# The order in which waits are written, and the place of activation table loads, in a graph network on eight cores

**Profiler page.** How to read it: one execution, slowest core, us unless ns; L and a number is a source line. 1 busy time by engine, 2 the same in 40 slices (tenths; PEclk the granted TensorE clock), 3 DMA queues, 4 the chain that set the end, 5 groups by cost and what they waited for, 6 DMA issues and landing times.

```text
span 176.2 us, 3616 instructions; the slowest of 8 cores (171.1 to 176.2 us)
## 1 busy us (share of the span) xinstructions
PE 166.6 (95%) x1250; PEld 116.7 (66%) x1250; DVE 139.4 (79%) x424; ACT 122.1 (69%) x219; POOL 100.7 (57%) x107
## 2 busy tenths in 40 slices
PE   7999996999989999999999999997999999999993
PEld 7988985985544545544545545543664689999993
DVE  0637579949998977997769769999899999995632
ACT  2053949478959998587777767539977979679540
POOL 1203538528994597958588597254574925427500
PEclk9999997599999999999999999999999999999999
DMA  4989820000021312114441714030211000010003
GB/s 87 219 97 321 240 77 0 0 4 2 10 49 29 61 37 60 35 29 98 50 89 30 91 32 89 0 61 4 60 30 32 4 0 2 4 60 0 36 27 119
DMA packets 20593, 10.01 MB, mean 57 GB/s; under 512 B 17888, under 2 KB 18400, under 8 KB 20576
## 3 DMA queue, kind: packets, MB, share of 16 engines
q1 hardware_dynamic: 20576, 9.78, 25.6%
HBM read 4.54 MB, written 1.05 MB: 32 GB/s over the span
## 4 chain that ended last, share of the span: by engine, by line
PE 49%; DVE 20%; ACT 11%; SPq 7%; DMA 6%; issue 5%; POOL 1%; DVEq 0%
DMA x<-x_in 6%; DVE rgate L461 3%; PE ps_R L844 3%; PE ps_R L846 3%; PE ps_R L845 3%; ACT rows L618 3%; PE ps_Z L844 3%; PE ps_Z L846 2%; PE ps_Z L845 2%; DVE state L480 2%; PE ps_Z L766 2%; PE ps_T L766 2%; SPq L212 2%; SPq L215 2%; DVE agg_lo L455 2%
## 5 line engine op out<-in xcount | busy, mean ns | idle before, releaser
L269 POOL TENSOR_TENSOR norm_rstd<-norm_var,minus_half 128x4 f32<-128x4 f32 (+1 forms) x18 | 17.9, 993 | 36.9 <-DVE norm_var L357 22.9
L300 POOL TENSOR_TENSOR kept<-zgate,state 128x512 f32<-128x512 f32 x20 | 26.0, 1298 | 11.1 <-ACT zgate L681 11.1
L295 POOL TENSOR_TENSOR state_lo<-state,state_hi 128x512 f16<-128x512 f32 x20 | 23.3, 1167 | 11.6 <-ACT state_hi L666 9.8
L618 ACT ACTIVATE rows<-x,norm_shift,norm_rstd 128x128 f32<-128x128 f32 x48 | 19.8, 482 | 10.3 <-POOL norm_shift L272 10.2
L345 DVE BATCH_NORM_STATS2 norm_stats<-x 128x6 f32<-128x128 f32 x64 | 14.1, 280 | 9.4 <-DMA x<-x_in 9.1
L675 ACT ACTIVATE rgate<-ps_R,brz,gscale 128x512 f32<-128x512 f32 x20 | 15.5, 773 | 5.1 <-PE ps_R L846 4.8
L461 DVE SCALAR_TENSOR_TENSOR rgate<-ps_H,bhn,rgate 128x512 f32<-128x512 f32 x20 | 14.9, 744 | 4.3 <-ACT rgate L675 3.3
L681 ACT ACTIVATE zgate<-ps_Z,brz,gscale 128x512 f32<-128x512 f32 x20 | 15.4, 772 | 2.6 <-PE ps_Z L846 2.5
L670 ACT ACTIVATE agg_hi<-ps_Q 128x512 f16<-128x512 f32 x20 | 11.9, 593 | 6.2 <-PE ps_Q L865 6.1
L455 DVE TENSOR_TENSOR agg_lo<-ps_Q,agg_hi 128x512 f16<-128x512 f32 x20 | 13.7, 685 | 1.1 <-ACT agg_hi L670 0.9
L864 PE MATMUL ps_Q<-pattern,node_hi 128*128 128x128 f16 x80 | 11.1, 219 | 0.4 <-issue 0.2
(11 more groups left out here) (299 smaller groups left out, 493.1 us busy)
## 6 DMA issues: line engine op xcount, KB each, us to landing
x<-x_in SPq DMA_DIRECT2D x4, 256.0 KB, 9.8
adjT<-adjT_in SPq DMA_DIRECT2D x4, 256.0 KB, 10.1
adj<-adj_in SPq DMA_DIRECT2D x4, 256.0 KB, 10.5
out<-hid SPq DMA_DIRECT2D x3, 256.0 KB, 2.5
fold_pack<-fold_in SPq DMA_DIRECT2D x1, 512.0 KB, 6.4
late_pack<-late_in SPq DMA_DIRECT2D x1, 448.0 KB, 10.1
node_hi<-state_hi SPq DMA_TRANSPOSE x16, 2.4
node_lo<-state_lo SPq DMA_TRANSPOSE x16, 2.5
```

Source lines behind the costliest of these rows:

```text
L269: nc.gpsimd.tensor_tensor(at(n.rstd, part), at(n.var, part), at(minus_half, part), ALU.pow)\
L295: nc.gpsimd.tensor_tensor(state_lo[g][:], state[g][:], state_hi[g][:], ALU.subtract).then_inc(state_ready, 1)
L300: nc.gpsimd.tensor_tensor(kept[g][:], zgate[g][:], state[g][:], ALU.mult).then_inc(kept_done, 1)
L618: last = nc.scalar.activation(of(rows, b), of(x, b), ACT.Relu, bias=n.shift[:, b:b + 1], scale=n.rstd[:, b:b + 1])
```

**Starting point.**

| what | before |
|---|---|
| median of 3 runs | 175.05 us (174.3 to 175.36) |
| span of the profiled execution, slowest core (core 0) | 176.2 us |
| spans of the other seven cores | 171.1 to 173.2 us |
| mean granted TensorE clock, core 0 and core 1 | 0.979 and 1.000 |
| TensorE busy | 166.6 us (95%), 1250 matmuls |
| VectorE busy | 139.4 us (79%), 424 instructions |
| ScalarE busy | 122.1 us (69%), 219 instructions |
| GpSimd busy | 100.7 us (57%), 107 instructions |
| instructions in all | 3616 |

**Reference program.**

```python
def reference(x, adj, nodemask, ...):
    # L0: mean over neighbours, one product, bias, relu
    adj_norm = adj / (sum(adj, -1) + 1e-8)
    y0 = relu(concat(h, adj_norm @ h) @ L0_weight + L0_bias)
    # L1: five steps of a gated recurrent unit on the pattern of adj
    A = (adj != 0)
    for l in range(5):
        agg = A^T @ (h @ weight[l])
        r = sigmoid(i_r + h_r); z = sigmoid(i_z + h_z)   # i_* from agg, h_* from h
        n = tanh(i_n + r * h_n)
        h = (1 - z) * n + z * h
    # L2: layer norm, then the scaled Laplacian L of the graph
    y2 = softplus(xn @ W_self + (L @ xn) @ W_neigh)
    # L3: sum over neighbours, then two dense layers
    y3 = relu(((1 + eps) * h + adj @ h) @ W1 + b1) @ W2 + b2
    h = relu(layernorm(x)); x = x + y      # around each layer
```

**Change tried.** In 28 functions the `wait_ge` calls ahead of an instruction are put in another order, so that the result that is expected last is waited for last. `take` is a wait like the others and is moved in the same way. In the gates and in softplus, `functions(table)`, which issues a table load when the table differs from the one at hand, stands ahead of the wait and not behind it. The set of waits, the instructions, their operands and the order of the work on each engine stay the same. The diff is shown for one function of each kind; `gather`, `leave`, `factors`, `statistics_of_rows` and `finish` on VectorE, `gate_z` on ScalarE, and `l0_products`, `state_r`, `state_z`, `message_z`, `lap_turn`, `l2_turn`, `l2_products`, `mix` and `hide1` on TensorE are changed in the same way.

```diff
...
             def reset(k):
                 r = rgate[STEP_GROUP[k]]
+                dve.wait_ge(h_ready, k + 1)
                 dve.wait_ge(r_done, k + 1)
-                dve.wait_ge(h_ready, k + 1)
                 nc.vector.scalar_tensor_tensor(r[:], psH[:], bhn[:], r[:], ALU.add, ALU.mult).then_inc(reset_done, 1)

             def candidate(k):
 
                 ps = bank_of["message_n"][k]
+                dve.wait_ge(i_ready, k + 1)
                 dve.wait_ge(reset_done, k + 1)
-                dve.wait_ge(i_ready, k + 1)
                 nc.vector.tensor_tensor(ps[:], ps[:], rgate[STEP_GROUP[k]][:], ALU.add).then_inc(pre_done, 1)

             def update(k):
                 g, ps = STEP_GROUP[k], bank_of["message_n"][k]
+                dve.wait_ge(kept_done, k + 1)
                 dve.wait_ge(new_part, k + 1)
-                dve.wait_ge(kept_done, k + 1)
                 nc.vector.scalar_tensor_tensor(state[g][:], ps[:], -SH, kept[g][:], ALU.mult, ALU.add).then_inc(state_new, 1)

...
             def gate_r(k):
+                functions(GATE_TABLE)
                 act.wait_ge(r_ready, k + 1)
-                functions(GATE_TABLE)
                 nc.scalar.activation(rgate[STEP_GROUP[k]][:], psR[:], ACT.Sigmoid, bias=brz[:, 0:1], scale=gscale[:])\
                   .then_inc(r_done, 1)

...
             def gate_n(k):
                 ps = bank_of["message_n"][k]
+                functions(GATE_TABLE)
                 act.wait_ge(pre_done, k + 1)
-                functions(GATE_TABLE)
                 nc.scalar.activation(ps[:], ps[:], ACT.Tanh, bias=bih[:, 2:3], scale=gscale[:]).then_inc(n_done, 1)

             def softplus(p):
 
                 here = seats(bank_of["l2_sum"][p], PIECES[p])
+                functions(SOFT_TABLE)
                 act.wait_ge(l2_summed, p + 1)
-                functions(SOFT_TABLE)
                 nc.scalar.activation(here, here, ACT.Softplus).then_inc(soft_done, 1)

             def l0_turn(g):
                 ps = bank_of["l0_turn"][g]
-                pe.wait_ge(norm0.rows_ready, g + 1)
                 if g == 0:
                     pe.wait_ge(ident_ready, 1)
                 take(ps, l0_rowsT_done, g + 1)
+                pe.wait_ge(norm0.rows_ready, g + 1)
                 turn(ps, rows, GROUPS[g]).then_inc(l0_turned, 1)

...
             def l0_sum(g):
                 ps = bank_of["l0_sum"][g]
-                pe.wait_ge(l0_neigh_done, g + 1)
                 pe.wait_ge(adjT_loaded[g], 16)
                 take(ps, l0_gathered, g + 1)
+                pe.wait_ge(l0_neigh_done, g + 1)
                 per_graph(ps, adjT, lambda b: of(neigh, b), GROUPS[g]).then_inc(l0_summed, 1)

             def transposes(g):
+                take(psT, state_hi_done, FIRST_STEP[g] + 1)
                 pe.wait_ge(norm1.rows_ready, g + 1)
-                take(psT, state_hi_done, FIRST_STEP[g] + 1)
                 turn(psT, rows, GROUPS[g]).then_inc(turned, 1)

             def aggregate(k):
                 g = STEP_GROUP[k]
+                take(psQ, agg_split, k + 1)
                 if STEP_LAYER[k] == 0:
+                    pe.wait_ge(pattern_done, g + 1)
                     pe.wait_ge(node_ready, g + 1)
-                    pe.wait_ge(pattern_done, g + 1)
                 else:
                     pe.wait_ge(hi_turned[g], 16 * STEP_LAYER[k])
                     pe.wait_ge(lo_turned[g], 16 * STEP_LAYER[k])
-                take(psQ, agg_split, k + 1)
                 for n, graph in enumerate(GROUPS[g]):
                     here = bass.ts(n, P)
                     nc.tensor.matmul(psQ[:, here], node_hi[g][:, here], of(pattern, graph), start=True, stop=False)

             def state_h(k):
                 g = STEP_GROUP[k]
-                pe.wait_ge(state_ready, k + 1)
                 if k == 0:
                     pe.wait_ge(w_lo_done, 1)
+                pe.wait_ge(state_ready, k + 1)
                 take(psH, reset_done, k + 1)
                 gate(psH, N_, LAYERS, state_hi[g][:], state_lo[g][:], True, True).then_inc(h_ready, 1)

...
             def message_r(k):
                 g, layer = STEP_GROUP[k], STEP_LAYER[k]
+                weights_split(k)
                 pe.wait_ge(agg_split, k + 1)
-                weights_split(k)
                 gate(psR, R_, layer, agg_hi[g][:], agg_lo[g][:], False, True).then_inc(r_ready, 1)

...
             def message_n(k):
                 g, layer, ps = STEP_GROUP[k], STEP_LAYER[k], bank_of["message_n"][k]
-                pe.wait_ge(agg_split, k + 1)
                 weights_split(k)
                 take(ps, state_new, k + 1)
+                pe.wait_ge(agg_split, k + 1)
                 gate(ps, N_, layer, agg_hi[g][:], agg_lo[g][:], True, True).then_inc(i_ready, 1)

             def out_turn(g):
                 ps = bank_of["out_turn"][g]
+                take(ps, x2_done, LAST_PIECE[g] + 1)
                 pe.wait_ge(state_new, LAST_STEP[g] + 1)
-                take(ps, x2_done, LAST_PIECE[g] + 1)
                 turn(ps, state[g], GROUPS[0]).then_inc(out_turned, 1)

...
             def l2_sum(p):
                 ps = bank_of["l2_sum"][p]
-                pe.wait_ge(l2_neigh_done, p + 1)
                 pe.wait_ge(lapT_done, PIECE_GROUP[p] + 1)
                 take(ps, x3_done, p + 1)
+                pe.wait_ge(l2_neigh_done, p + 1)
                 for b in PIECES[p]:
                     nc.tensor.matmul(seat(ps, b), of(rowsT, b), l2_w[:, 0, :], start=True, stop=False)
                     last = nc.tensor.matmul(seat(ps, b), of(lapT, b), of(neigh, b), start=False, stop=True)

...
             def hide0(p):
                 ps = bank_of["hide0"][p]
+                take(ps, hid0_done, p + 1)
                 pe.wait_ge(mixedT_done, p + 1)
-                take(ps, hid0_done, p + 1)
                 per_feature(ps, w1[:, 0, :], rowsT, PIECES[p]).then_inc(hid0_made, 1)

...
             def project(p):
                 ps = bank_of["project"][p]
+                take(ps, out_done, p + 1)
                 pe.wait_ge(hid0_done, p + 1)
                 pe.wait_ge(hid1_done, p + 1)
-                take(ps, out_done, p + 1)
                 for b in PIECES[p]:
                     for t in range(HID):
                         last = nc.tensor.matmul(seat(ps, b), of(hid[t], b), w2[:, t, :], start=(t == 0), stop=(t == HID - 1))

```

More of the change, by code:

```diff
@@ L385, in gather @@
             def gather(g):
-                dve.wait_ge(l0_summed, g + 1)
                 dve.wait_ge(l0_biased, g + 1)
                 dve.wait_ge(row_inv_done, g + 1)
+                dve.wait_ge(l0_summed, g + 1)
                 for b in GROUPS[g]:
@@ L483, in leave @@
                 ps = bank_of["out_turn"][PIECE_GROUP[p]]
-                dve.wait_ge(out_turned, PIECE_GROUP[p] + 1)
                 if p == 0:
                     dve.wait_ge(mask_ready, 1)
+                dve.wait_ge(out_turned, PIECE_GROUP[p] + 1)
                 for b in PIECES[p]:
@@ L505, in factors @@
             def factors():
+                dve.wait_ge(has_sums, 1)
                 dve.wait_ge(sums_rooted, ROOT_PARTS)
-                dve.wait_ge(has_sums, 1)
                 nc.vector.tensor_tensor(sums[:], sums[:], has_sum[:], ALU.mult).then_inc(sums_kept, 1)
@@ L549, in statistics_of_rows @@
                 last.then_inc(l2_moments_done, 1)
+                dve.wait_ge(inner_done, p + 1)
                 dve.wait_ge(l2_moments_done, p + 1)
-                dve.wait_ge(inner_done, p + 1)
                 nc.vector.tensor_scalar(at(norm2.minus_mean, part), at(l2_mv, part)[:, :, 0], -1.0, None, ALU.mult)
@@ L575, in finish @@
                 part = PIECES[p]
+                dve.wait_ge(b2_added, p + 1)
                 dve.wait_ge(projected, p + 1)
-                dve.wait_ge(b2_added, p + 1)
                 nc.vector.tensor_tensor(across(out, part), seats(bank_of["project"][p], part), across(skip, part), ALU.add)\
@@ L812, in l0_products @@
                 ps = bank_of["l0_products"][g]
-                pe.wait_ge(l0_rowsT_done, g + 1)
                 if g == 0:
@@ L816, in l0_products @@
                 take(ps, l0_neigh_done, g + 1)
+                pe.wait_ge(l0_rowsT_done, g + 1)
                 per_graph(ps, rowsT, lambda b: l0_w[:, 1, :], GROUPS[g]).then_inc(l0_neigh_made, 1)
@@ L924, in lap_turn @@
                 ps = bank_of["lap_turn"][g]
+                take(ps, lapT_done, g + 1)
                 pe.wait_ge(adj_scaled, g + 1)
-                take(ps, lapT_done, g + 1)
                 turn(ps, adj, GROUPS[g]).then_inc(lap_turned, 1)
@@ L930, in l2_turn @@
                 ps = bank_of["l2_turn"][p]
+                take(ps, l2_rowsT_done, p + 1)
                 pe.wait_ge(norm2.rows_ready, p + 1)
-                take(ps, l2_rowsT_done, p + 1)
                 turn(ps, centred, PIECES[p]).then_inc(l2_turned, 1)
@@ L936, in l2_products @@
                 ps = bank_of["l2_products"][p]
-                pe.wait_ge(l2_rowsT_done, p + 1)
```

(5 more changed lines are left out.)

**Predicted.** The prediction took TensorE to bound the kernel, with 49% of the chain that ended last. VectorE 0.3, TensorE 0.2 and table loads 0.1 summed to 0.6 us off 175.05, or 174.5 us, range 173.3 to 175.7.

**After the run.** The kernel now needs 2.0% more time.

The change made the kernel slower: 178.39 us (median of 4 runs, 177.83 to 179.77) against 175.21 us, a ratio of 1.0205 with a 95% interval of 1.0159 to 1.0251. The prediction was 174.5 us, and its range ended at 175.7 us. The profiled execution has a span of 177.0 us on core 4; the eight cores took 173.6 to 177.0 us (median 174.7), where before they took 171.1 to 176.2 us (median 172.1). So the whole chip lost time, and not the slowest core alone. All ratios here leave disturbed runs out, so that they are not quite the quotients of the medians.

What follows compares the result with a forecast made beforehand.

Steps and rivals of the forecast that it cites:

- only the step from the last event to the start of its instruction can shrink: All moved waits: no operand, buffer or order of work changes; starts come sooner, 0.6 us in all with table loads.
- the idle time in sum (0.1 us for seven): VectorE, ahead of candidates and updates, seven each: all 40 give at most 0.6 us, perhaps 0.3 us on the chain.
- The forecast for TensorE: TensorE's 1.9 us stall for ScalarE's rows stays; the start behind comes 0.05 us sooner, 0.2 us with few other stalls.
- The table loads: Four loads; only the one before the first softplus stands behind an idle wait, 0.46 us; at most 0.1 us reaches the end.
- The strongest way to the other side: Shifted starts open a gap on TensorE, its clock falls, 3 us of work takes 6, near 178 us; slower by over 1%: 0.07.

**Why the prediction was wrong.**

**What it is about.** The prediction said 174.5 us, 0.6 us faster than 175.05 us, with 0.07 for slower by over 1%. The kernel took 178.39 us, 2.0% more than before.

**The step that failed: "only the step from the last event to the start of its instruction can shrink".** The right step was named, with the wrong sign. The prediction held that an engine starts soonest behind the wait that is written last. In the compiled program the wait written first stays on the instruction, and the others become an instruction of their own ahead of it. So the change took the late event off the instruction. That is the main cause: each such start came 0.07 to 0.09 us later and not sooner, and one of these late starts set off a collision of 1.0 us. A candidate started 0.04 us behind its reset before the change and 0.11 us after it; an update 0.03 and 0.11 us; a reset behind ScalarE's gate 0.03 and 0.11 us; TensorE's transposes behind ScalarE's rows 0.05 and 0.14 us. Instructions with one wait stayed at 0.03 to 0.04 us. The trace before could have told it: `take_new`, VectorE's product between the tanh and the update, whose late wait was written last already, started 0.11 us behind the tanh (39.02 + 0.75 = 39.77, start at 39.88 on core 7), and its neighbours 0.03 to 0.04 us behind theirs. The prediction looked at the idle time in sum (0.1 us for seven), took it as the most that could be won, and did not lay the gaps of the two ways of writing beside each other. With `take_new`'s two waits swapped in the kernel before, its gap fell from 0.11 to 0.03 us, and 174.44 us was measured, a ratio of 0.9973 (0.9935 to 1.0012).

**The term that was missing: a collision on SBUF, the largest single part of the loss.** The prediction had no term for two engines that get in each other's way when a start shifts. VectorE's third `pattern<-adj`, float32 to float16 in SBUF, started 0.05 us ahead of GpSimd's `state_lo`, also in SBUF, before and 0.04 us behind it after. The instruction that starts first is not held up; the other waits. `pattern` took 0.42 us before and 1.40 us after, on seven of eight cores, in front of the first reset, so that the next steps all came 1.0 us later. What turned the order was `gather`, VectorE's function that adds TensorE's sums of the first layer, four calls, which now starts 0.13 us behind TensorE's sums and not 0.04 us (core 7). With `gather`'s waits changed alone the kernel before took 1.0 us more from its first recurrent step to its end (137.8 against 136.8 us, the median of the four cores where it is shortest), and 0.57% in time. With `gather` alone put back in the changed kernel, `pattern` took 0.42 us on all cores and the loss fell from 2.05% to 0.51% in time, and by 1.0 us between the same two points; why the time gave back more is open. With all waits as changed and `pattern` moved behind the first candidate, so that only the collision was gone, the loss was 0.79%, and 0.9 us came back. So this one collision makes about 1.0 of the 2.5 us that the four least delayed cores lost between these two points (136.8 us before, 139.3 us after), more than any other single place.

**The rest of the 2.5 us.** TensorE's 20 functions changed alone cost 0.4 us between these points and nothing that the time shows (1.0002). By subtraction, the other 1.1 us (1.44 without `gather`, less 0.36) is left for the other seven functions of VectorE, which were not run by themselves, so that this part is argued and not shown; candidates, updates and resets are 60 starts there, 0.07 to 0.08 us later each, or at most 60 x 0.08 = 4.8 us. If the 1.1 us is all theirs, about a quarter of it lay on the path. The time of the whole kernel grew by 3.2 us, 0.7 us more than these 2.5 us, and that difference is not explained.

**The forecast for TensorE** was 0.2 us gained, from a start 0.05 us sooner behind its longest stall for ScalarE's rows, 1.9 us, and behind the few others. That stall was on core 0 of one execution; none of the other 15 cores of the two traces has it. And transposes behind ScalarE's rows start 0.09 us later, 0.14 and not 0.05 us behind them.

**The table loads** were judged nearly rightly: at most 0.1 us was to reach the end, and nothing did. The load ahead of the first softplus lost its 0.46 us of idle time, and VectorE took the next gate up when its own statistics ended. The table loads moved alone gave 1.0010 (0.9960 to 1.0059), and no difference between the first recurrent step and the end (136.8 us in both).

**The strongest way to the other side** was put as a gap on TensorE that brings the lower clock, at 178 us. The time came near that, but for another reason: between cores whose mean clock was 1.000 the loss is there too, 2.5 us (136.8 us on cores 2 and 4 before, 139.3 us on cores 0, 3 and 7 after, from the first recurrent step to VectorE's end). That the rival's 178 us came near is luck. On core 4 such a gap with a lower clock (0.57 from 120 to 124 us) did come on top, behind a late DMA transpose; such late transposes are in the trace before too, and no run tells whether the change makes them more frequent.

**What to carry to other kernels.**

Look at the compiled program for where a wait sits before the order of `wait_ge` calls is changed: here the first one written rides on the instruction, so that the event expected last is to be written first, worth 0.07 us at each start that is bound by it. Measure it in the trace before by laying two neighbours with one and with two waits beside each other, event to start. And where a `tensor_scalar` of VectorE and an instruction of GpSimd start within 0.1 us of each other on SBUF, a shift of 0.1 us anywhere ahead can cost 1 us: such a pair should be put apart in the program, or the order fixed by hand. Look for instructions that take longer at one place than at others: in the kernel before, the `norm_minus_mean` of 128x4 that takes 0.17 us elsewhere took 0.91 or 0.92 us on all eight cores at one place, under GpSimd's `node_lo`. What moving it would give was not tried.

**What was not expected of the hardware.**

A start behind an event costs 0.03 to 0.04 us on VectorE when the wait is on the instruction, and 0.10 to 0.11 us when it stands alone ahead of it (in each of eight traces, some 30 to 112 starts of a kind). On TensorE the two are 0.05 and 0.14 us (4 to 8 starts in each trace). These are so steady (the middle half of the values within 0.01 us, or 0.02 us at most) that the collision between `pattern` and `state_lo`, 0.05 us apart, falls the same way on every core where the two meet, six to eight of the eight in each of the seven executions that were profiled with both in this place, and turns with one line of text. A VectorE instruction of 0.42 us that starts 0.04 us behind a GpSimd instruction of 1.16 us takes 1.40 us; in the other order the GpSimd instruction takes 1.38 us.
